# A four-stage audio tail in rounds of two groups, and convolutions with their border taps last

### What is the reference?

```python
h = relu(cnorm(conv(x, conv0_w, conv0_b, 5, 3), n0_w, n0_b))   # reflect padding
h = relu(cnorm(conv(h, conv1_w, conv1_b, 4, 2), n1_w, n1_b))
h = relu(cnorm(conv(h, conv2_w, conv2_b, 2, 1), n2_w, n2_b))
h = relu(cnorm(conv(h, conv3_w, conv3_b, 2, 1), n3_w, n3_b))
f = transpose(h)                                   # (64, 128, 128)
z = gelu(gelu(f @ mlp_w1 + mlp_b1) @ mlp_w2 + mlp_b2)
imp = sigmoid((z @ mlp_w3 + mlp_b3)[..., 0]) + TEMP
cs = cumsum(imp / sum(imp) * 64)
p = maximum(cs[:, :, None] - arange(64), 0)        # wmat: differences of p
pooled = einsum('btn,btc->bnc', wmat, f)
h = relu(cnorm(transpose(pooled), n4_w, n4_b))     # (64, 128, 64)
h = h + attention(layernorm(h))                    # softmax(Q K^T / 8) V
h = h + experts(layernorm(h))                      # in, two layers (shared + routed + identity), out
```

### Which lines change?

In the tail a round has two groups, and four stages are in flight instead of three parts: front (turn the features, pool over time), first (norm, queries, keys and values), second (scores to residual) and experts, each with two PSUM banks of its own; four slots of buffers remain. The loops over rounds are written out. GpSimd computes the inverse roots with a power, both layer norms in one subtract-and-multiply for each clip, and the bias sum; the sums of expert weights and the loads of the tail's weights move to the MLP's block, the sums to GpSimd. The features are read without the staging copy. The softmax sums come from a column of ones beside V. Each expert is fetched with one DMA instead of two. In the convolutions the taps that touch a border column come last in a tile, and PE waits for the border copies only ahead of them.

```diff
-W = 4
+W = 2
+SLOTS = 4
...
             def conv1(g, s, fill):
 
                 clip = g * 4 + s
-                pe.wait_ge(h0_pads, clip * 4 + 4)
                 until(pe, y_done, left_before(g, s))
                 n = 0
-                for tap in range(8):
-                    m, phase = divmod(tap, 4)
-                    r = (phase + 2) % 4
+                for m, r in INNER_TAPS + BORDER_TAPS:
+                    tap = 4 * m + (r + 2) % 4
                     o = m + (1 if r < 2 else 0)
+                    if n < 12:
+                        pe.wait_ge(h0_low, clip * 4 + r + 1)
+                    elif n == 12:
+                        pe.wait_ge(h0_pads, clip * 4 + 4)
                     for w, x in PASSES:
                         mm = nc.tensor.matmul(CONV[s % 2][:, :], wc[:, w, tap, :], A0[:, s % 2, x, r, o:o + T1],
                                               start=(n == 0), stop=(n == 23))
...
-            def conv_small(g, level, s, fill):
+            def conv_small(g, level, s, fill, done):
                 tile = (level, s)
+                pe.wait_ge(al_done, done)
                 until(pe, y_done, left_before(g, tiles_of(g, conv_tiles, FULL).index(tile)))
                 n = 0
                 first, buf, w = (8, A1, T2) if level == 2 else (12, A2, T3)
                 dst = CONV[bank_of(tile)]
                 cl = slice(2 * s, 2 * s + 2) if level == 2 else slice(0, 4)
-                for tap in range(4):
-                    m, phase = divmod(tap, 2)
-                    psi = 1 - phase
+                for m, psi in ((0, 0), (1, 1), (0, 1), (1, 0)):
+                    tap = 2 * m + 1 - psi
                     o = m + (1 - psi)
+                    if n == 6:
+                        pe.wait_ge(a_pads, 2 * done)
                     for wp, x in PASSES:
                         mm = nc.tensor.matmul(dst[:, :], wc[:, wp, first + tap, :], buf[:, x, psi, cl, o:o + w],
                                               start=(n == 0), stop=(n == 11))
...
-                pe.wait_ge(a_pads, 2 * (splits_before(g) + norms.index((1, 2 * s + 1)) + 1))
-                conv_small(g, 2, s, fill)
+                conv_small(g, 2, s, fill, splits_before(g) + norms.index((1, 2 * s + 1)) + 1)
...
+            for dst, name in ((tail.wx[:, :, :, :], "wr"), (tail.wsh[:, :, :], "ws"), (tail.wattn[:, :, :], "attn"),
+                              (tail.bv[:, 0, :], "bv"), (tail.bv[:, 1, :], "bv"), (tail.bo[:, :], "bo"),
+                              (tail.wi[:, :], "wi"), (tail.wo[:, :], "wo"), (tail.route[:, :], "route")):
+                sp.dma_start(dst, a[name]).then_inc(tail.loaded, 16)
...
+            pool.wait_ge(tail.loaded, 16 * TAIL_LOADS)
+            for part in range(2):
+                shared_part = tail.wsh[:, part, :].unsqueeze(1).broadcast_to([P, NE, EW])
+                nc.gpsimd.tensor_tensor(tail.wx[:, part], tail.wx[:, part], shared_part, ALU.add).then_inc(tail.summed, 1)
+            pool.wait_ge(tail.summed, 2)
+            mats = tail.wx[:, :, :, 0:P].rearrange("p l e h -> p (l e) h")
+            nc.gpsimd.tensor_tensor(mats, mats, ident[:, :].unsqueeze(1).broadcast_to([P, 2 * NE, P]), ALU.add)\
+                .then_inc(tail.summed, 1)
...
+ROUNDS = NG // W
+LAG = {"front": 2, "first": 1, "second": 0, "experts": -1}
+
+
+def groups(k, part):
+
+    first = (k + LAG[part]) * W
+    return [q for q in range(first, first + W) if 0 <= q < NG]
+
...
-        def rounds(steps):
-
-            def one(k, parts):
-                at = {"front": k + 1, "attention": k, "experts": k + -1}
-                for part, step in steps:
-                    if part == "once" and isinstance(k, int) and k == 0:
-                        step()
-                    elif part in parts:
-                        for h in range(W):
-                            step(at[part] * W + h, h)
-            return one
-
-        def each_round(eng, steps):
-            one = rounds(steps)
-            one(-1, ("front",))
-            one(0, ("attention", "front"))
-            with eng.Fori(1, ROUNDS - 1) as k:
-                one(k, ("attention", "experts", "front"))
-            one(ROUNDS - 1, ("attention", "experts"))
-            one(ROUNDS, ("experts",))
-
-        def att(h):
-            return bank[h]
-
...
+        def front_bank(q):
+            return bank[q % W]
+
+        def first_bank(q):
+            return bank[W + q % W]
+
+        def second_bank(q):
+            return bank[2 * W + q % W]
+
+        def expert_bank(q):
+            return bank[3 * W + q % W]
+
+        rounds = range(-LAG["front"], ROUNDS + 1)
...
+            def weights(q):
+                pool.wait_ge(halves[q * GS // (B // 2)].ready, 2)
+                pool.wait_ge(pooled, q - S + 1)
+                pooling_weights(nc, pool, shared, E, wm_steps, (q - S) * 3, q, q % S)
+
+            def inverse_root(norm, n, q):
+                pool.wait_ge(constants, 1)
+                pool.wait_ge(var_eps[norm], q + 1)
+                nc.gpsimd.tensor_tensor(sd[:, q % S, norm, 1, 0:n], sd[:, q % S, norm, 0, 0:n], power[:, 0:n], ALU.pow)\
+                    .then_inc(invroot[norm], 1)
+
+            def layer_norm(i, H, q):
+                inverse_root(1 + i, GS, q)
+                pool.wait_ge(invroot[1 + i], q + 1)
+                until(pool, norm_turned[1 + i], q - S + 1)
+                for c in range(GS):
+                    ins = nc.gpsimd.tensor_scalar(Xa[:, q % S, i, c, :], H[:, q % S, c, :], mv[:, q % S, 1 + i, c, 0:1],
+                                                  sd[:, q % S, 1 + i, 1, c:c + 1], ALU.subtract, ALU.mult)
+                ins.then_inc(normed[1 + i], 1)
+
+            def with_bias(q):
+                pool.wait_ge(h1_ready, q + 1)
+                until(pool, o_ready, q - S + 1)
+                nc.gpsimd.tensor_tensor(H1b[:, q % S], H1[:, q % S], tail.bo[:, :].unsqueeze(1).broadcast_to([P, GS, D]),
+                                        ALU.add).then_inc(h1b_ready, 1)
+
+            for k in rounds:
+                for q in groups(k, "first"):
+                    layer_norm(0, H0, q)
+                for q in groups(k, "front"):
+                    inverse_root(0, 2, q)
+                for q in groups(k + 1, "front"):
+                    if q >= S:
+                        weights(q)
+                for q in groups(k, "second"):
+                    layer_norm(1, H1, q)
+                for q in groups(k, "second"):
+                    with_bias(q)
 
...
+            def probs(q):
                 act.wait_ge(shift_ready, q + 1)
+                until(act, probs_turned, q - S + 1)
                 for c in range(GS):
-                    nc.scalar.activation(PR[:, h, c, :], att(h)[:, c * P:(c + 1) * P], ACT.Exp, scale=D ** -0.5,
-                                         bias=mx[:, h, 1, c:c + 1], accum_out=psum_[:, h, 0, c:c + 1])\
-                        .then_inc(probs_ready, 1)
+                    ins = nc.scalar.activation(PR[:, q % S, c, :], second_bank(q)[:, c * P:(c + 1) * P], ACT.Exp,
+                                               scale=D ** -0.5, bias=mx[:, q % S, 1, c:c + 1])
+                ins.then_inc(probs_ready, 1)
...
+            def residual(q):
                 dve.wait_ge(attended, q + 1)
+                sums = second_bank(q)[:, 0:GS * (D + 1)].rearrange("p (b d) -> p b d", b=GS)
+                nc.vector.reciprocal(psum_[:, q % S, :], sums[:, :, D]).then_inc(inv_sum, 1)
...
+            importance_add(nc, dve, half, buffers, LG)
+            for k in rounds:
+                for q in groups(k, "second"):
+                    maxima(q)
+                for q in groups(k, "first"):
+                    moments_first(q)
+                for q in groups(k, "front"):
+                    features(q)
+                for q in groups(k, "front"):
+                    moments_pooled(q)
+                for q in groups(k, "first"):
+                    values(q)
+                for q in groups(k, "second"):
+                    residual(q)
+                for q in groups(k, "front"):
+                    norm_pooled(q)
+                for q in groups(k, "second"):
+                    moments_second(q)
+                for q in groups(k, "experts"):
+                    outputs(q)
+                if k == rounds[0]:
+                    importance_cumulate(nc, dve, half, buffers)
...
+                    mm = nc.tensor.matmul(second_bank(q)[:, c * (D + 1):(c + 1) * (D + 1)], PT[:, q % S, c, :],
+                                          Vt[:, q % S, c, :], start=True, stop=True)
...
-            Fr, A, E = "front", "attention", "experts"
-            each_round(pe, [(A, turn_pooled), (E, turn_normed(1)), (E, hidden0(0)),
-                            ("once", lambda: importance_turn(nc, pe, half, buffers, ident, bank[6:8])),
-                            (E, hidden0(1)), (A, turn_normed(0)), (A, queries_keys), (A, values), (E, hidden(0)),
```

(254 more changed lines are left out.)

277 lines of the change are left out of this document (85 added, 192 removed).

### What did one profiled run look like?

One profiled execution on the slowest core, in us unless ns is written; L12 is line 12 of the kernel. 1 busy time (PEld: TensorE's weight loads), 2 busy tenths in 40 slices (PEclk: granted clock), 3 DMA queues, 4 the chain that ended last, 5 costly groups with the idle time before them and its releaser, 6 DMA issues. The chain is left out here.

```text
span 1337.4 us, 17356 instructions
## 1 busy us (share of the span) xinstructions
PE 1122.4 (84%) x5161; PEld 811.0 (61%) x5178; DVE 804.2 (60%) x1828; ACT 662.1 (50%) x1317; POOL 195.5 (15%) x618
## 2 busy tenths in 40 slices
PE   4660889999999999999999953899999956688786
PEld 3550556666666666666666631677777735577676
DVE  7997355667766667766667756433333438755831
ACT  1443345566555566555566532333443425465564
POOL 1344000111000111000111100000000337331000
PEclk9555889999999999999999975899999977687786
DMA  3234211111111111111110100000000020111212
GB/s 140 65 95 124 83 54 40 40 52 43 40 54 40 42 52 41 40 54 42 44 48 27 40 1 1 0 0 1 1 2 1 1 81 1 57 47 41 69 49 57
DMA packets 57425, 57.27 MB, mean 43 GB/s; under 512 B 15127, under 2 KB 49411, under 8 KB 56835
## 3 DMA queue, kind: packets, MB, share of 16 engines
q1 hardware_dynamic: 56514, 56.11, 13.7%
q10 hardware_dynamic: 832, 0.20, 0.1%
HBM read 36.16 MB, written 11.53 MB: 36 GB/s over the span
## 5 line engine op out<-in xcount | busy, mean ns | idle before, releaser
L779 PE MATMUL bank<-A,wc 128*128 128x512 f32 x1536 | 439.3, 433 | 17.6 <-POOL A L378 17.6
L779 PEld LDWEIGHTS bank<-A,wc 128*128 128x128 f32 x1536 | 295.9, 193 | 95.8 <-POOL A L378 34.0
L624 DVE SCALAR_TENSOR_TENSOR A<-bank,A 128x512 fp32r<-128x512 f32 x256 | 171.6, 681 | 159.6 <-ACT A L451 159.3
L451 ACT ACTIVATE A<-bank 128x512 fp32r<-128x512 f32 x256 | 151.5, 600 | 136.0 <-PE bank L765 130.8
L1148 PE MATMUL bank<-Z,W 128*128 128x512 f32 x768 | 182.0, 393 | 4.3 <-issue 4.3
L799 PE MATMUL bank<-A,wc 128*128 128x512 f32 x576 | 165.3, 434 | 5.5 <-POOL A L388 5.4
L1148 PEld LDWEIGHTS bank<-Z,W 128*128 128x128 f32 x768 | 145.5, 190 | 36.4 <-issue 4.7
L1074 ACT ACTIVATE Z<-bank,cols 128x512 f32<-128x512 f32 x128 | 87.8, 690 | 148.6 <-PE bank L1148 148.6
L462 ACT ACTIVATE Y<-bank,bc 128x512 f32<-128x512 f32 x112 | 77.0, 688 | 133.2 <-PE bank L779 88.9
L765 PE MATMUL bank<-R,W 108*128 108x512 bf16 x256 | 101.7, 399 | 37.3 <-DMA R<-scratch 32.5
L799 PEld LDWEIGHTS bank<-A,wc 128*128 128x128 f32 x576 | 111.4, 195 | 32.7 <-POOL A L388 11.7
(11 more groups left out here) (161 smaller groups left out, 1407.0 us busy)
## 6 DMA issues: line engine op xcount, KB each, us to landing
R<-scratch SPq DMA_DIRECT2D x192, 144.0 KB
scratch<-S SPq DMA_DIRECT2D x44, 192.0 KB, 2.1
GW<-wx SPq DMA_DIRECT2D x128, 64.5 KB, 1.9
xs<-in_xpad SPq DMA_DIRECT2D x1, 2562.5 KB, 11.4
wx<-in_wr SPq DMA_DIRECT2D x1, 2064.0 KB
out<-O SPq DMA_DIRECT2D x16, 128.0 KB, 2.0
wraw<-in_wconv SPq DMA_DIRECT2D x1, 1024.0 KB, 5.4
R<-in_mlp SPq DMA_DIRECT2D x1, 1024.0 KB, 4.9
```

Of the source, the lines that this page charges most:

```text
L451: nc.scalar.activation(A0[:, slot, 0, r, 1:T1 + 1], P0[r % 2][:, :], ACT.Relu).then_inc(h0_high, 1)
L624: nc.vector.scalar_tensor_tensor(A0[:, slot, 1, r, 1:T1 + 1], P0[r % 2][:, :], 0.0, A0[:, slot, 0, r, 1:T1 + 1].bitcast(F32), ALU.max, ALU ...
L779: mm = nc.tensor.matmul(CONV[s % 2][:, :], wc[:, w, tap, :], A0[:, s % 2, x, r, o:o + T1], start=(n == 0), stop=(n == 23))
```

### What were the times without the change?

| | before |
|---|---|
| median of three runs | 1337.56 us (1336.7 to 1338.51) |
| profiled execution, its own time | 1339.2 us |
| its span | 1337.4 us |
| PE busy | 1122.4 us (84%) |
| DVE busy | 804.2 us (60%) |
| ACT busy | 662.1 us (50%) |
| GpSimd (POOL) busy | 195.5 us (15%) |
| convolutions, 170 to 870 us: PE busy | 639.92 of 700 us |
| MLP, 870 to 1085 us: PE busy | 209.25 of 215 us |
| tail, 1085 to 1337 us: PE busy | 186.71 of 252 us |

### Faster or slower?

New time over old: 1.0315, so slower.

| | before | after |
|---|---|---|
| median | 1338.03 us (1336.7 to 1339.75, 4 runs) | 1380.34 us (1379.6 to 1381.06, 4 runs) |
| ratio to before | 1 | 1.0315, 95% interval 1.0298 to 1.0333 |
| span of the profiled execution | 1337.4 us | 1379.0 us |
| convolutions, to the MLP's first table load on ACT | 832.3 us | 807.4 us |
| MLP, from there to the tail's first table load on ACT | 252.8 us | 260.8 us |

The kernel is 3.2% slower. The change has three effects, and they are of both signs: the convolutions end 24.9 us earlier, the MLP takes 8.0 us more, and the tail 58.5 us more; 58.5 + 8.0 - 24.9 = 41.6 us, the difference of the two spans.

What follows compares the result with a forecast made beforehand. The prediction took PE's work to bound the tail, with 215 us instead of 252, and 13 us gained in the convolutions: 1337.6 - 37 - 13 = 1287.6 us. It predicted 1288 us, between 1256 and 1320 in 8 cases of 10.

Steps and rivals of the forecast that it cites:

- PE has up to four independent chains to draw on: Tail: four stages of two groups each give PE up to four independent chains, so PE's work sets the end.
- stays below PE: Tail: GpSimd takes new operations, drops the staging of Fs, keeps some 50 us of pooling weights, and stays less busy than PE.
- 60 to 70 us for the 192 new operations: Tail, GpSimd: 128 operations of 128x64, 48 powers and 16 bias sums, estimated from 0.7 us for 128x520.
- The way to a slower kernel: Tail: GpSimd's norms in both chains; at 1 us an operation, GpSimd busy some 235 us, kernel near 1358 us; slower 0.05.
- The tail, 215 us forecast: Tail after the MLP: 175 us of PE work plus about 40 us of filling, draining and stalls, 37 us less than 252.
- 175 us at a higher clock: Tail: PE's work, taken as 175 us at a clock somewhat above 0.74, where PE was busy 186.71 us.
- The convolutions, 13 us forecast: Convolutions: nearly all of PE's 17.6 and 5.4 us waits for border copies go; 13 us net gain.
- some 10 us for meeting DVE sooner: Convolutions: a PE that runs ahead meets DVE sooner at the next place, leaving 13 us net of 17.6 and 5.4 us.
- The sums of expert weights: Tail: the experts' sums listed among the work DVE loses, with no separate size given.

### Why was the prediction wrong?

The prediction was 1288 us and faster; the kernel became slower, 1380.34 us. The main cause is that the change puts both layer norms on GpSimd, and they stand in the one chain that every round of the tail goes through: with the subtract-and-multiply of the norms moved to DVE and nothing else changed, the kernel took 1338.26 us, 42.1 us less, as much as the whole loss. The tail then takes 268.6 us, still 16.3 more than before, and the MLP 8.0 us more; the convolutions' gain of 25.6 us about pays for these two. In terms of the forecast, the tail came out 96 us above its 215 us, the MLP 8.0 us above no change, and the convolutions gained 12 us more than the 13 counted on.

- **"PE has up to four independent chains to draw on", so that PE's work sets the end.** This is the step that failed. Four stages are in flight, but each engine takes their steps in one fixed order, and PE's order begins a round with the transpose of a norm that is the last thing the round before makes. That ties the stages into a ring. In the trace a turn of it takes 35.3 us for two groups, 14 of them in GpSimd's norms, while PE is idle 109 of 311 us in the tail. That the order ties them, a change of order alone shows: with the norms on DVE and the experts one round later the kernel took 1334.75 us, and with DVE's output additions moved ahead of its norm after attention as well, 1300.87 us. That is some 37 us faster than the kernel before, in rounds of two groups. On the changed kernel itself this order was not run; there DVE's additions are done 1.8 us before the norm that PE waits for (1194.50 against 1196.26 us), so it is GpSimd's norm, and not the place of the additions, that holds PE there.
- **GpSimd "stays below PE".** True by busy time, 168.31 against 201.78 us, and of no use: the new operations' latency on the chain counted, not their sum. The sum was also sized wrongly. I estimated 60 to 70 us for the 192 new operations from 0.7 us for 128x520, which is about half of that for each; they took 72.6 + 44.2 + 11.3 = 128.1 us, since an operation of 128x64 takes 584 ns and a power over 128x4 1.02 us. At the full 0.7 us the estimate would have been 134 us.
- **The way to a slower kernel.** As the strongest rival I named the right engine and the right place, the norms behind one another in one stream, but asked for 1 us an operation and some 235 us of GpSimd work before it would show, and gave it 5%. With 584 ns an operation and 168 us of work it came to 1380 us, more than the 1358 us that I set for it.
- **The tail, 215 us forecast.** It took 310.8 us. PE's work was taken as 175 us at a higher clock; it was 201.78 us at a granted clock of 0.70, lower than the 0.74 of before, while PE idled more. With the ring loosened (1300.87 us) the clock was 0.80 and PE's busy time 186.68 us, so even then the 175 us were too few; the tail of that kernel took 230.7 us.
- **The convolutions, 13 us forecast.** The mechanism was right and the size off: the part alone is worth 25.6 us. Of the 23.0 us of waits for border copies I took off some 10 us for meeting DVE sooner, but the wait for DVE's RS didn't grow (22.1 us against 22.5), and the waits for the low parts grew by only 6.5 us in the kernel after. The rest of the gain is in PE's matmuls themselves: the busy time of those of the last three convolutions fell by 9.5 us (439.3 + 165.3 to 433.1 + 162.0), at a granted clock in the convolutions of 0.97 against 0.96. Why it fell was not tried.
- **The sums of expert weights** I counted as work that DVE loses. On GpSimd, in the MLP, they held up DVE: one subtraction of 0.69 us lasted 8.59 us. With the sums left out the kernel took 1373.04 us, 7.3 us less. The forecast had no term for the MLP.

What isn't settled is the share of the norms' powers. They stay on GpSimd in every variant, at about 2 us for two groups twice a round; no run took them off it. In the fastest variant, of 1300.87 us, the chain still passes all four, some 4.1 of the 26.3 us of a round. The parts of the change in the tail that should help (one transfer for each expert, the column of ones, no staging copy) were not timed apart either.

### What carries over to other kernels?

Before counting how many stages are in flight, follow one round through the orders of all engines until it comes back to where it began: if the first step of an engine's round waits for the last step of another's, including one that only frees a buffer or a PSUM bank, the round lasts as long as that ring, even with every engine idle for part of it. Work moved to an engine with time to spare must be priced by its latency where it lands in the ring, and small operations by the duration of one small operation, not by their share of a large one. When a change has parts in different stages, time them apart: here a gain of 25.6 us lay under a loss.

### What did the runs show of the hardware?

- On GpSimd a small operation took far more than its share of a large one, and how much depended on which operation it was: 584 ns for 128x64 with two scalars from tiles, against 661 ns for 128x520 with two constants; 1.02 us for a power over 128x4 and 0.70 us over 128x2. The same 128x64 operation takes 360 ns on DVE. The Trainium skill, page "GPSIMD Engine Reference", section "3.1 Elementwise — side-by-side cycle accounting", names two software hops for each instruction on GpSimd but no time for them. These runs bound such a fixed cost: with the sums of expert weights cut down to two columns, one addition over 128x2 took 196 ns in all, and a cast over 128x2 takes 189 ns. So a cost common to every instruction isn't the whole of the 584 ns; whether the scalars from tiles make up the rest was not tried.
- In the MLP, DVE operations that met a long GpSimd sum lasted until it ended: 0.69 us became 8.59, and a cast of 0.42 us with one input became 3.39 us. With the sums left out the longest of these subtractions took 1.45 us and the longest cast 0.85.
- PE's granted clock in the tail was the lower, the more PE idled there: 0.70 in the changed kernel with 109 of 311 us idle, 0.72 with the norms on DVE and 74 of 269 us idle, 0.74 before with 65 of 252, 0.80 with the ring loosened and 43 of 230.
